# Reordering the start of a feed-forward block: turns and first products ahead of the second layer

**Profiler page.** How to read it: one execution, slowest core, us unless ns; L and a number is a source line. 1 busy time by engine, 2 the same in 40 slices (tenths; PEclk the granted TensorE clock), 3 DMA queues, 4 the chain that set the end, 5 groups by cost and what they waited for, 6 DMA issues and landing times. The chain is left out here.

```text
span 1507.2 us, 38734 instructions
## 1 busy us (share of the span) xinstructions
PE 1466.3 (97%) x16021; PEld 1169.7 (78%) x16021; DVE 1236.6 (82%) x2082; ACT 981.4 (65%) x1604; POOL 1023.9 (68%) x970
## 2 busy tenths in 40 slices
PE   9999999999999999999999999999999899998898
PEld 7788888888888888888888888888877566665434
DVE  7888898888988889888898888988885799988547
ACT  4667657676576765667666676575644788887444
POOL 4656667766677666776667766677568699986534
PEclk9999999999999999999999999999999899999999
DMA  5210002100121001210012100010106445543001
GB/s 138 72 41 8 19 26 72 42 14 19 26 72 41 16 18 27 71 43 14 17 26 72 43 15 16 26 44 18 36 15 150 148 155 164 161 147 87 1 1 56
DMA packets 91766, 82.00 MB, mean 54 GB/s; under 512 B 17652, under 2 KB 79816, under 8 KB 91592
## 3 DMA queue, kind: packets, MB, share of 16 engines
q1 hardware_dynamic: 91456, 79.49, 18.2%
q10 hardware_dynamic: 136, 0.04, 0.0%
HBM read 50.79 MB, written 14.68 MB: 43 GB/s over the span
## 5 line engine op out<-in xcount | busy, mean ns | idle before, releaser
L880 POOL TENSOR_TENSOR e_h_lo<-e_h_f,e_h_hi 128x512 fp32r<-128x512 f32 x192 | 260.6, 1365 | 199.4 <-ACT e_h_hi L652 196.4
L651 ACT ACTIVATE e_h_f<-e_pr,e_h_bias 128x512 f32<-128x512 f32 x192 | 131.9, 687 | 217.2 <-PE e_pr L194 212.7
L1001 DVE TENSOR_TENSOR e_am<-e_sc,c_amask 128x1024 f32<-128x1024 f32 x184 | 216.5, 1217 | 47.1 <-PE e_sc L453 47.1
L2022 DVE TENSOR_REDUCE x_mx<-x_psS 128x4 f32<-128x1024 f32 x128 | 154.5, 1211 | 30.2 <-PE x_psS L1606 30.2
L192 PE MATMUL e_tr<-e_W_hi,e_h_hi 128*128 128x256 f32 x576 | 165.4, 287 | 1.0 <-POOL e_h_lo L880 1.0
L192 PE MATMUL e_pr<-e_yT_hi,e_W_hi 128*128 128x512 f32 x384 | 165.9, 432 | 0.1
L193 PE MATMUL e_tr<-e_W_lo,e_h_hi 128*128 128x256 f32 x576 | 162.9, 283 | 0.0
L194 PE MATMUL e_tr<-e_W_hi,e_h_lo 128*128 128x256 f32 x576 | 162.9, 283 | 0.0
L1774 ACT ACTIVATE x_ex<-x_psT 128x1024 f32<-128x1024 f32 x128 | 131.0, 1023 | 45.5 <-PE x_psT L1628 43.3
L193 PE MATMUL e_pr<-e_yT_lo,e_W_hi 128*128 128x512 f32 x384 | 151.0, 393 | 0.0
L194 PE MATMUL e_pr<-e_yT_hi,e_W_lo 128*128 128x512 f32 x384 | 149.7, 390 | 0.0
(11 more groups left out here) (316 smaller groups left out, 4427.2 us busy)
## 6 DMA issues: line engine op xcount, KB each, us to landing
e_raw_m<-in_L_attn_W_dram SPq DMA_DIRECT2D x12, 1024.0 KB, 5.5
x_qs<-query_rows SPq DMA_DIRECT2D x48, 256.0 KB
e_x_raw<-e_x_blocks SPq DMA_DIRECT2D x352, 32.0 KB, 1.9
x_ks<-key_rows SPq DMA_DIRECT2D x48, 128.0 KB, 2.8
query_rows<-x_q_hi SPq DMA_DIRECT2D x16, 256.0 KB, 2.3
query_rows<-x_q_lo SPq DMA_DIRECT2D x16, 256.0 KB, 2.3
x_ctok<-in_ctx_dram SPq DMA_DIRECT2D x8, 256.0 KB, 2.9
x_xo<-in_x_dram SPq DMA_DIRECT2D x8, 256.0 KB, 2.8
```

The lines of the kernel that those rows point to most:

```text
L651: act.activation(h_f[:, m % HR, :], ps_pr[m % 2][:, :], ACT.Gelu, bias=h_bias[:, l * FC + m:l * FC + m + 1])
L880: pool.tensor_tensor(h_lo[:, m, :], h_f[:, m % HR, :], h_hi[:, m, :].bitcast(F32), ALU.subtract).then_inc(h_lo_done, 1)
L1001: dve.tensor_tensor(am[:, s % 2, c, :, :, :], ps_sc[:, :, c * 2 * P:(c + 1) * 2 * P].rearrange("p r (h n) -> p r h n", n=P), amask[:, :].u ...
L2022: dve.tensor_reduce(mx[:, N % 2, :, 0:HG].rearrange("p i (a h) -> p h a i", a=2)[:, pair], ps_s[pair][:, :, :].rearrange("p a (i j) -> p a ...
```

**Old kernel.**

| what | value |
|---|---|
| median of three runs | 1510.44 us (1509.41 to 1511.5) |
| profiled execution | 1508.9 us, its span 1507.2 us |
| TensorE busy (PE) | 1466.3 us, 97% of the span |
| VectorE busy (DVE) | 1236.6 us, 82% |
| GpSimd busy (POOL) | 1023.9 us, 68% |
| ScalarE busy (ACT) | 981.4 us, 65% |
| mean granted TensorE clock | 0.996 |

**Task.**

```python
def _L0_ffn_ref(x, ...):                     # x: 8 x 256 x 256
    gf = _global_net(x.mean(axis=1, keepdims=True), ...)   # 256 -> 128 -> 64 -> 1, gelu, gelu, sigmoid
    out = x
    for _ in range(3):
        h = gelu(out @ w1 + b1)              # 256 -> 256, "up"
        h = gelu(h @ w2 + b2)                # 256 -> 128, "second"
        h = gelu(h @ w3 + b3)                # 128 -> 64,  "third"
        tf = sigmoid(h @ w4 + b4)            # 64 -> 1,    "fourth"
        coupling = 0.1 + adaptive_range * (0.7 * gf + 0.3 * tf - 0.5) * 2.0
        out = out + coupling * twist(out)    # twist swaps and negates quarters of a row
    return out
```

**Patch.** Lists of the three engines are reordered. On TensorE `rows_in(2, .)` comes ahead of `second(0, 1)`, `up(1, 0, 0)` ahead of `out_project(B - 1)`, and `rows_in_half(1)` ahead of `second(1, 0)`; in stage 1 `up(2, 0, 0)` comes ahead of `second(1, 1)`, and `up(2, 0, 1)` and `up(2, 1, 0)` move forward, the latter ahead of `fourth(1)`. ScalarE's list follows. VectorE does `rows_half(1)` ahead of `shares(0, 1)`. No operation is added or dropped.

```diff
@@ TensorE, CrossTensor items()
             ffn.up(0, 1, 1)
-            ffn.second(0, 1)
             ffn.rows_in(2, 0)
             ffn.rows_in(2, 1)
+            ffn.second(0, 1)
+            ffn.up(1, 0, 0)
             out_project(B - 1)
             ffn.third(0)
             ffn.rows_in_half(0)
             pe.wait_ge(z_done, QB * B)
             ffn.fourth(0)
-            ffn.up(1, 0, 0)
             ffn.up(1, 0, 1)
+            ffn.rows_in_half(1)
             ffn.second(1, 0)
-            ffn.rows_in_half(1)
             ffn.up(1, 1, 0)
             ffn.up(1, 1, 1)
             ffn.stages()
@@ VectorE, CrossVector items()
             ffn.rows_half(0)
             ffn.shares(0, 0)
+            ffn.rows_half(1)
             ffn.shares(0, 1)
-            ffn.rows_half(1)
             ffn.update(0, 0)
             ffn.update(0, 1)
@@ TensorE, FeedTensor stages()
             for stage in range(1, HALVES):
                 after = stage + 1 < HALVES
-                if stage > 1:
-                    second(stage, 0)
+                if stage == 1:
+                    up(2, 0, 0)
+                    second(1, 1)
+                    globals_first(1)
+                    up(2, 0, 1)
+                    globals_second(1)
+                    third(1)
+                    up(2, 1, 0)
+                    globals_third(1)
+                    fourth(1)
+                    up(2, 1, 1)
+                    continue
+                second(stage, 0)
                 second(stage, 1)
-                if stage == 1:
-                    globals_first(1)
                 if after:
                     up(stage + 1, 0, 0)
...
-                if stage == 1:
-                    globals_second(1)
                 third(stage)
                 if after:
                     up(stage + 1, 0, 1)
...
-                if stage == 1:
-                    globals_third(1)
                 fourth(stage)
                 if after:
                     up(stage + 1, 1, 0)
@@ ScalarE, FeedScalar stages(): the same order for stage 1, and
             second(0, 1)
+            up(1, 0, 0)
             third(0)
             fourth(0, 0)
             fourth(0, 1)
-            up(1, 0, 0)
             up(1, 0, 1)
```

More of the change, by code:

```diff
@@ L2472, in stages @@
                 after = stage + 1 < HALVES
-                if stage > 1:
-                    second(stage, 0)
+                if stage == 1:
+                    up(2, 0, 0)
+                    second(1, 1)
+                    globals_first(1)
+                    up(2, 0, 1)
+                    globals_second(1)
+                    third(1)
+                    up(2, 1, 0)
+                    globals_third(1)
+                    fourth(1, 0)
+                    fourth(1, 1)
+                    up(2, 1, 1)
+                    continue
+                second(stage, 0)
                 second(stage, 1)
-                if stage == 1:
-                    globals_first(1)
                 if after:
                     up(stage + 1, 0, 0)
-                if stage == 1:
-                    globals_second(1)
                 third(stage)
```

**Effect.** The kernel needs nearly the same time, 0.32% less.

The changed kernel took 1504.8 us, the median of 6 runs (1504.6 to 1505.37), against 1509.61 us for the kernel before beside it (6 runs, 1508.32 to 1511.5): a ratio of 0.9968, 95% interval 0.9955 to 0.9981, so 4.8 us or 0.32% faster. A second comparison on another occasion gave 1504.92 us (8 runs) against 1508.9 us (13 runs), ratio 0.9976 (0.9966 to 0.9986), 4.0 us faster.

A forecast was written before the change was run, and what follows sets the result against it. TensorE, not full, sets the end from the feed-forward's start, then the update's chain behind the fourth layer. Packing 5.0 us less 1.8 us paid back gives 3.2 us; 1510.44 - 3.2 = 1507.2 us, range 1505.7 to 1508.9.

The forecast's parts named there:

- the earlier transposes: At the last projection: turning the third tile's rows ahead of the second layer brings VectorE's copies and transposes sooner; wait 1.7 us.
- the fixed chain behind stage 1's fourth layer: Tanh to update takes 6.85 us and next products need it; TensorE has 5.2 us of work there, stalls about 1.6 us.
- no delay from VectorE: Slower case: VectorE, held at the last rows, delays the first update, holding TensorE over 6 us: about 1513.5 us; slower 0.06.
- the packing term: TensorE waits at second layer (2.4 us), last projection (1.7) and last tile's first products (0.9) filled: about 5.0 us.
- the base: Time of the kernel before, 1510.44 us, from which the forecast subtracted 3.2 us.

**Why the prediction was right about the mechanism and short on the size.**

The forecast was 1507.2 us, 3.2 us faster, range 1505.7 to 1508.9; the kernel took 1504.8 us, below the range.

**Main cause.** The kernel is faster because ready turns and products fill TensorE's waits in stage 0, and the largest piece is at the last projection: with the turns and first products of the third tile moved there alone, the part of the kernel from the last untouched product group to the end was 2.82 us shorter than before and the time 2.9 us lower (1505.79 against 1508.73 us). The earlier turns of the last rows together with VectorE's copies ahead of the second shares add 1.34 us; without VectorE's swap that part of the kernel is 1.36 us longer than with the whole change. The new order in stage 1 adds nothing: alone it made that part 0.63 us longer, and taking it out of the whole change made it 0.34 us shorter. The sum 2.82 + 1.34 - 0.34 = 3.82 us is the gain of the whole change by the way its terms are formed and no check of them; the 0.63 us measured on its own beside the 0.34 us shows how far the pieces depend on one another.

**Right: the earlier transposes.** The forecast said that turning the third tile's rows sooner lets VectorE copy them sooner, so that the projection's transposes come sooner too. VectorE's transposes (x_oT) before, and then after the change:

```profile
1415.62 0.76 DVE L2040 STREAM_TRANSPOSE x_oT<-x_on 128x256 f32<-128x256 f32 x2
```

```profile
1413.84 0.77 DVE L2040 STREAM_TRANSPOSE x_oT<-x_on 128x256 f32<-128x256 f32 x2 [1.19 <-POOL x_on L1934]
```

Counted from the start of the last untouched product group they begin at 5.16 us in place of 6.56. Before, they stood behind the copies on VectorE; after, VectorE is idle for 1.19 us and waits only for GpSimd's normalised rows.

**Right: the fixed chain behind stage 1's fourth layer.** The forecast said that the next cycle's products cannot come sooner than tanh, shares, products and update allow, that a product group moved ahead of the fourth layer is paid back, and that TensorE would stall about 1.6 us. In all eight traces (the kernel before, the whole change twice, five variants) the next cycle's products start 8.04 or 8.05 us behind the fourth layer, and the stall measured 1.6 us. Putting that one group back behind the fourth layer removed the stall and gave 1502.95 us, 2.0 us below the whole change beside it (1504.92).

**Right: no delay from VectorE.** The forecast's way to a slower kernel was that VectorE, held up at the last rows, would bring the first update late. The update of the next cycle's first tile was ready at 1427.23 us, about 0.8 us before TensorE came to its products, and the chain stayed on TensorE there. The price of this outcome, 1513.5 us, was set without a sum, and no run reached it. The margin is small: with stage 1's old order the mean network's product started only when VectorE's sums were done, 0.3 us later than TensorE could have come to it by the spacing in the kernel before.

**Failed: the packing term, forecast at "about 5.0 us".** It measured 5.6 us: the fourth layer came 3.77 us sooner after the start of the last untouched product group (29.04 against 32.81 us), with one group of 1.83 us more ahead of it. The forecast added up the listed waits only. A wait also costs a slower group behind it: a product group takes longer when it starts as soon as its wait ends than when it follows running products. Chain of the kernel before:

```profile
1429.21 3.69 PE f_bank L2262 x8
...
1433.66 1.98 PE f_bank L2320 x4
```

After the change the same second layer took 1.72 us behind running products, 0.26 us less, the projection 1.73 us instead of 1.99, and three groups of products 5.15 us, which is 1.72 each, against 1.85 (3.69 / 2). In the trace with stage 1's order put back the second layer again took 1.98 us. The granted clock does not explain it: it was 1.00 from 1408 to 1450 us before and from 1408 to 1445 us after. The Trainium skill, page "TensorE: Matmul & The Clock Gate", section "Step-by-step: what each phase is for", says that a matmul on its own pays for draining the array, which a stream hides behind the next one; the direction agrees with these rows, and the size, 0.26 us for each restart, is theirs. Three such restarts make 0.8 us. Against them stands 0.3 us: the turns of the last rows fill only 0.45 of the 0.77 us for which the third tile's second layer waits for its gelu, and the rest of that wait stays. That comes to 5.0 + 0.8 - 0.3 = 5.5 of the 5.6 us. So the gain from the sum should have been 5.6 - 1.8 = 3.8 us.

**Failed: the base, forecast at 1510.44 us.** This is the larger part: the forecast stood 2.4 us above the measurement, and the packing term accounts for 0.6 us of it. The base was the median of three runs. Beside the changed kernel the kernel before took 1509.61 us (6 runs), and on the later occasions 1508.73 us (35 runs) and 1508.9 us (13 runs), so the base was 1.5 to 1.7 us too high. From these, 3.8 us less is 1504.9 to 1505.1 us, beside 1504.8 and 1504.92 us measured. The spread of the single runs (1507.76 to 1512.62 us in 35) is wide enough for a median of three to miss by that much, and for the first comparison to show 4.8 us and the second 4.0 us; whether the occasion plays a part is open.

**What to carry to other kernels.**

When work is moved into an engine's waits, find the next point where another engine's chain of fixed length starts, and count only how much sooner that start comes: work moved ahead of the start is paid back, as the 1.8 us group was here, and work left behind it fills the chain's time for nothing. Price a removed wait as its listed length, or the length of the work that fills it where that is shorter, plus what the group behind it loses by restarting (0.26 us here). For a gain near 0.2%, look at the spread of the base runs before setting the range: the three here lay from 1509.41 to 1511.5 us, as wide as two thirds of the gain that was forecast.

**What the runs showed of the hardware that was not expected.**

**A half-speed stretch of TensorE ahead of the change that differs from run to run.** The granted clock in the early cross-attention, kernel before and then after the change (columns: window, us, busy us of PE, PEld, DVE, ACT and POOL with counts, granted clock, DMA share, GB/s):

```profile
1171.00:1174.00 3.00, 3.00 (x22) 2.09 (x24) 1.34 (x2) 1.72 (x3) 2.81 (x6) 0.50 0.00 0
1174.00:1177.00 3.00, 3.00 (x24) 1.83 (x17) 1.21 (x2) 1.70 (x4) 0.97 (x2) 0.55 0.62 178
```

```profile
1171.00:1174.00 3.00, 3.00 (x22) 2.21 (x25) 1.33 (x2) 1.61 (x3) 2.76 (x6) 0.51 0.00 0
1174.00:1177.00 3.00, 2.60 (x29) 1.51 (x18) 1.94 (x2) 2.53 (x5) 1.09 (x2) 1.00 0.53 178
```

Before, TensorE waited 1.32 us for VectorE until 1164.87, and about 1166.5 its clock fell to the lower level (0.50, that is 1.2 of 2.4 GHz); it stayed there through a further wait of 1.38 us for ScalarE until near 1177 us, and the same four score products took 0.79 us instead of 0.50. After the change the same first wait ended at 1164.98, but the clock fell only between 1170 and 1171 us, behind two more waits of 1.71 us for ScalarE and 1.17 us for VectorE, and was back at full level by 1174 us. Where it falls and how long it lasts differs between the traces, all of it over 200 us ahead of the first instruction that the change moves. In the 35 runs of the kernel before, the five above 1511 us had a mean clock of 0.994 or 0.995, and none at 0.996 or above took more than 1510.41 us. The 0.38 us by which the last untouched product group started sooner after the change (1408.68 against 1409.06 us) may come from there; no run isolates it.

**VectorE's work on SBUF rows slows to less than half beside GpSimd's product.** The pair of shares took 0.74 us alone and 1.68 us beside GpSimd, the update's addition 1.75 us beside it and 0.68 us alone. Copies out of PSUM were not stretched: a pair of them took 0.76 us at 1422.56, all of it beside the GpSimd product of 1421.98 to 1423.75, and 0.76 us as well in the kernel before at 1428.31, with GpSimd idle. The Trainium skill, page "SBUF — State Buffer", section "SBUF: two separate sides", says that the two engines share one pair of ports, which one of them holds for a whole instruction; the trace agrees: each stretched VectorE operation ends after the GpSimd product of 1.77 us beside it has ended. About 2 us of the fixed chain of 8.04 us are such time (1.68 - 0.74 and 1.75 - 0.68); no run took it away.
